# A windowed-attention and mixture-of-experts layer: the row maximum over 48 keys per half block, interleaved keys and queries, and the scatters one step later

## The chip, the cores and the metric

The kernel runs on one core of a Trainium2 chip. The time is the device time of one execution in microseconds (us), and the median of several executions is compared. A profiled execution gives the trace from which the rows below are read.

## The reference, cut to what matters

The input is 16 sequences of 512 tokens with 128 features. The layer is `x + attention(layernorm(x))`, then `x + moe(layernorm(x))`.

- Attention has 16 query heads of 8 features and 4 key/value heads, so 4 query heads share a key head. Queries and keys are RMS-normalised and rotated; each query sees itself and the 31 tokens before it (a window of 32). After the softmax and the values come a 2 by 2 mixing of neighbouring heads and an output projection.

```python
mask = (pos[:, None] >= pos[None, :]) & (pos[:, None] - pos[None, :] < 32)
scores = jnp.where(mask, einsum('bhqd,bhkd->bhqk', q, k_full) * scale, finfo.min)
att = softmax(scores);  y = einsum('bhqk,bhkd->bhqd', att, v_full)
```

- The second half routes each token to 2 of 8 experts (a router matmul, two maxima, gates) and adds the gated expert outputs.

## The kernel before, in words

Everything is float32 except masks. The 8192 tokens are 64 tiles of 128 (NT), four tiles to a sequence (TPS). The program of each engine is written out by hand as a loop over steps: in step `s` an engine does, for each stage with lag `L`, the work of tile `s - L`. The lags stand in one table (`L_XH` 5 to `L_SCAT` 27). Engines meet by semaphores alone. Steps 0 to 76 are the attention half; later steps are drained inside the loop over the 143 expert blocks (the second half).

In one step of the attention half:

- **PE** turns tiles (`transposes`), weighs the values (`weigh_values`, L599, 32 matmuls: four column groups of 32, one for each chunk of 32 queries), projects, multiplies by the router and by the output weights, turns the maxima (L698), and computes scores (`attend`, L640 to L653). A float32 matmul shows as two MATMULs with a weight load (LDWEIGHTS, engine PEld) each.
- `attend(s)` works on tile `a = s - 9` and on tile `b = s - 11`. Each tile has four chunks (CH) of 32 tokens, each on its own 32 rows of the array and in its own PSUM bank `chb[:, c]`. Columns 0 to 255 of a bank get the scores of `a` with queries on the partitions, which serve for the maximum alone. Columns 256 to 511 get the scores of `b` with keys on the partitions, less the maximum, which serve for the exponentials. One matmul over all 512 columns writes the masks first.
- **DVE** takes the row maximum of the scores of `a` in two halves (`largest`, L953, each over two chunks of 256 columns), normalises `y` once PE has weighed the values (`rec`, L1000), turns queries and keys (L1018, 32 by 32 blocks, into `qk`), applies the rotation (L1045, semaphore `t12_ok`), and does the router's small steps. Once in four steps, at the end of a step with `s % 4 == 3`, it writes the destination rows of a sequence (`slot_numbers`, L936, semaphore `slot_ok`).
- **ACT** takes the exponentials of `b` in two halves (L436) and does copies and scalings between.
- **POOL** (GpSimd) adds and scales the rotated queries and keys (`t3` L1324/L1325, `tq` L1340/L1343), and issues two indirect DMAs for each tile that scatter its normalised rows to the experts' places (L1314): one between `t3` and `tq`, one after `tq`. The first waits for `slot_ok` of its sequence. With `L_SCAT` 27 the first tile of a sequence is scattered in the very step at whose end DVE writes its destinations.
- **SP** issues the plain DMAs, among them the shifted keys (`qk` to `qk`, keys of the chunk before) and the values into `vext`.

In `qk`, `mx`, `pT` and `vext` the order of 128 rows or columns is (head, token) before: 32 tokens of one head side by side.

Of the kernel before, what the change touches and what calls it, by code (L numbers as in the profile page):

```python
# [15 lines left out]
P = 128  # L16
# [4 lines left out]
CH = P // WIN  # L21
TPS = SEQ // P
NT = SEQS * TPS
TOK = SEQS * SEQ
QF, KF = HEADS * HD, KV * HD
RF = QF + KF
# [28 lines left out]
(L_TY, L_XN2, L_TX2, L_RT, L_RANK, L_SCAT) = (14, 19, 20, 20, 23, 27)  # L55
# [5 lines left out]
MEM = 8  # L61
# [83 lines left out]
def kernel_body(nc, x, w_proj, rope, gain, wo_self, wo_pair, mix_self, mix_pair, w_router,  # L145
                w_gu, w_dn, ident_in, eyes_in, masks_in, selg_in, tri_in, region_in, cells_in, out):
# [7 lines left out]
    with ExitStack() as ctx:  # L154
# [16 lines left out]
        eyes, masks = sb("eyes", [P, P], BF16), sb("masks", [P, 3, 4 * P], BF16)  # L171
        selg, selr = sb("selg", [P, P]), sb("selr", [P, P], F32R)
        tri = sb("tri", [P, 2, P], BF16)
# [96 lines left out]
        for_mask = ((eyes, eyes_in), (masks, masks_in), (selg, selg_in))  # L270
# [21 lines left out]
        def _(sp):  # L292
# [13 lines left out]
            def step(s):  # L306
                q = group(s, 1)
                if q is not None and q + 4 < SEQS:
                    sp.wait_ge(ln1_stats, (TPS + 1) * (q + 1))
                    load_x(q + 4)  # L310

                q = group(s, L_XT + 1)
                if q is not None:
                    sp.wait_ge(v_ok, (q + 1) * TPS)
                    sp.dma_start(v_dram[q * SEQ:(q + 1) * SEQ, :].rearrange("(t p) f -> p t f", p=P),
                                 vtok[:, q % 2 * TPS:(q % 2 + 1) * TPS, :]).then_inc(v_saved, 16)

                t = tile(s, L_TR)
                if t is not None:
                    r = t % 8  # L320
                    sp.wait_ge(tr_ok, t + 1)
                    sp.dma_start(qk[WIN:P, r, 2 * P:3 * P], qk[0:P - WIN, r, P:2 * P]).then_inc(kp_in[r], 16)
                    if t % TPS:
                        sp.dma_start(qk[0:WIN, r, 2 * P:3 * P], qk[P - WIN:P, r - 1, P:2 * P]).then_inc(kp_in[r], 16)

                q = group(s, L_XT + 2)
                if q is not None:
                    sp.wait_ge(v_saved, (q + 1) * 16)
                    wait(sp, pv_done, (q - 1) * TPS)
                    src = v_dram[q * SEQ:(q + 1) * SEQ, :].rearrange("(t c k) f -> k t c f", c=CH, k=WIN)  # L330
                    for g in range(KV):
                        sp.dma_start(vext[g * WIN:(g + 1) * WIN, q % 2 * TPS:(q % 2 + 1) * TPS, :,
                                          g * HD:(g + 1) * HD],
                                     src[:, :, :, g * HD:(g + 1) * HD]).then_inc(v_in, 16)
# [226 lines left out]
        def _(pe):  # L561
# [21 lines left out]
            def weigh_values(t):  # L583


                pe.wait_ge(exp_ok, 2 * t + 2)
                pe.wait_ge(v_in, (t // TPS + 1) * KV * 16)
                wait(pe, y_ok, t)
                for j, half in ((j, half) for j in range(J) for half in range(2)):
                    for c in range(CH):  # L590
                        first = t % TPS == 0 and c == 0
                        if half == 1 and first:
                            continue
                        if half == 0:
# [3 lines left out]
                        at, row, col = half * P + j * WIN, c * WIN, j * VX  # L598
# [24 lines left out]
            def attend(s):  # L623
# [9 lines left out]
                lo, hi = 0 if a is not None else 2 * P, 4 * P if b is not None else 2 * P  # L633
                for c in range(CH):
                    form = 0
                    if c == 0 and a is not None and a % TPS == 0:
                        form = 1
                    if c == 0 and b is not None and b % TPS == 0:
                        form = 2
                    last = nc.tensor.matmul(chb[:, c, lo:hi], eyes[rows[c], :], masks[rows[c], form, lo:hi],  # L640
                                            start=True, stop=False, skip_group_check=True)
                if a is not None:
                    for c in range(CH):
                        last = nc.tensor.matmul(chb[:, c, 0:2 * P], qk[rows[c], a % 8, 0:P], qk[rows[c], a % 8, P:3 * P],  # L644
                                                start=False, stop=(b is None), skip_group_check=True)
                if b is not None:
# [4 lines left out]
                    for half in range(2):  # L651
                        for c in range(CH):
                            last = nc.tensor.matmul(chb[:, c, (2 + half) * P:(3 + half) * P],  # L653
                                                    qk[rows[c], b % 8, (1 + half) * P:(2 + half) * P],
                                                    qk[rows[c], b % 8, 0:P],
                                                    start=False, stop=(half == 1), skip_group_check=True)
# [123 lines left out]
        def _(dve):  # L780
# [524 lines left out]
        def _(pool):  # L1305
            nc.gpsimd.memset(vext[:, :, :, :], 0.0).then_inc(ones_ok, 1)
            pool.wait_ge(ones_ok, 1)
            for g in range(KV):
                nc.gpsimd.memset(vext[g * WIN:(g + 1) * WIN, :, :, KF + g], 1.0).then_inc(c_mem, 1)
            nc.gpsimd.memset(qk[0:WIN, :, 2 * P:3 * P], 0.0).then_inc(c_mem, 1)  # L1310
# [115 lines left out]
def _constants():  # L1426
# [13 lines left out]
    for prev_s, prev_t in ((old, old.T), (none, old.T), (old, none)):  # L1440
        forms.append(np.concatenate([np.tile(m, (1, 4)) for m in (cur, prev_s, cur.T, prev_t)], 1))
    selg = np.zeros((CH, WIN, KV, WIN))
    for g in range(KV):
        selg[:, g, g] = 1
# [10 lines left out]
        "eyes_in": np.tile(np.eye(WIN), (CH, 4)).astype(bfloat16),  # L1455
        "masks_in": np.tile(np.stack(forms, 1), (CH, 1, 1)).astype(bfloat16),
        "selg_in": selg.reshape(P, P).astype(f),
        "tri_in": np.stack([np.triu(np.ones((P, P)), 1), np.ones((P, P))], 1).astype(bfloat16),
# [21 lines left out]
```

## Time and profile before

| | |
|---|---|
| median of 3 runs | 698.6 us (692.74 to 700.0) |
| profiled execution, its own time | 695.95 us |
| its span from the first to the last instruction | 694.1 us |
| mean granted TensorE clock | 0.894 of full |
| PE busy / DVE busy / ACT busy / POOL busy | 534.8 / 423.2 / 370.4 / 344.2 us |

Busy times overlap, since the engines run side by side; a matmul's end in the trace is modelled. A row of the timeline gives the start, the duration, the engine, the line of the kernel, the operation, output and inputs, and in brackets the idle time of the engine before it and what ended it.

### The profile page before, as it was taken

To read this page: it belongs to the slowest core of one execution; us is meant where nothing else is said; L and a number is where in the kernel's file an instruction comes from. 1 tells how busy PE (TensorE), PEld (TensorE's weight loads), DVE (VectorE), ACT (ScalarE), POOL (GpSimd) and SP (SyncE) were. 2 spreads that over 40 slices of the span, in tenths; PEclk is the share of its full clock that TensorE was granted. 3 is DMA by queue.
4 is the path that set the end of the run, shared out by engine and by line. 5 is a ranking of instruction groups with operands and counts; after the bars stand their busy time and mean duration, and the time that the engine had idled before them with its cause. 6 is when DMAs were issued, how large, how long until landed. Compare 5 with 4: busy or idle time off the path is not lost.

```text
span 694.1 us, 25617 instructions
## 1 busy us (share of the span) xinstructions
PE 534.8 (77%) x8607; PEld 463.1 (67%) x8607; DVE 423.2 (61%) x1702; ACT 370.4 (53%) x1170; POOL 344.2 (50%) x536
## 2 busy tenths in 40 slices
PE   3789988888888888867476666987777787779781
PEld 1577776667667676645376566977677776769681
DVE  6688988889888889757533223644434344435444
ACT  4467766766666666634365333555444354446550
POOL 4223366666667766650533753244345444443454
PEclk9899999999999999977558798898989899989996
DMA  7333333332222222221212232243334334344343
GB/s 210 74 68 73 74 92 84 82 82 54 63 66 52 55 49 51 49 55 36 71 48 73 77 85 69 81 111 104 105 106 111 97 104 110 96 113 114 109 107 99
DMA packets 126319, 58.31 MB, mean 84 GB/s; under 512 B 54000, under 2 KB 121712, under 8 KB 126192
## 3 DMA queue, kind: packets, MB, share of 16 engines
q1 hardware_dynamic: 117424, 38.99, 22.4%
q0 software_dynamic: 8192, 16.79, 8.8%
q8 instruction: 73, 1.20, 0.8%
q10 hardware_dynamic: 576, 0.88, 0.4%
q14 instruction: 54, 0.44, 0.2%
HBM read 28.11 MB, written 24.58 MB: 76 GB/s over the span
## 4 chain that ended last, share of the span: by engine, by line
PE 36%; issue 11%; another core or an unknown queue 2%; DVE 1%; ACT 1%; DMA 0%; ACTq 0%; POOLq 0%; POOL 0%; DVEq 0%
PE chb L741 20%; PE pp L766 6%; PE pv L766 6%; PE tp L758 3%; PE pm L684 0%; ACT sil L526 0%; DMA ga<-expert_out,row_all 0%; PE tp L579 0%; DVE yb L1274 0%; POOLq L154 0%; POOL ga L1376 0%; ACT L555 0%; DVE acc L1280 0%; ACTq L540 0%
## 5 line engine op out<-in xcount | busy, mean ns | idle before, releaser
L1376 POOL DMA_INDIRECT ga<-expert_out,row_all x128 | 121.5, 950 | 163.1 <-DMA expert_out<-yb 65.2
L1314 POOL DMA_INDIRECT expert_in<-xn,slot_r x128 | 126.6, 989 | 118.7 <-DVE slot_r L936 93.7
L741 PE MATMUL chb<-xbT,wcur 128*128 128x128 f32 x1144 | 171.3, 299 | 0.0
L741 PEld LDWEIGHTS chb<-xbT,wcur 128*128 128x128 f32 x1144 | 159.7, 216 | 0.0
L1267 DVE TENSOR_TENSOR hT<-sil,chb 128x256 f32<-128x256 f32 x143 | 60.0, 420 | 141.2 <-ACT sil L526 79.1
L526 ACT ACTIVATE sil<-chb 128x256 f32<-128x256 f32 x143 | 54.8, 383 | 160.9 <-remote 77.7
L436 ACT ACTIVATE pT<-chb 128x512 f32<-128x512 f32 x128 | 76.9, 601 | 77.1 <-PE chb L653 62.8
L758 PE MATMUL tp<-ident,xb 128*128 128x128 f32 x143 | 44.3, 310 | 67.5 <-issue 61.9
L953 DVE TENSOR_REDUCE mx<-chb 128x8 f32<-128x512 f32 x128 | 86.1, 680 | 12.1 <-PE chb L653 11.6
L543 ACT COPY wcur<-wgu 128x512 f32 x143 | 89.8, 628 | 5.6 <-issue 4.9
L599 PE MATMUL pv<-vext,pT 128*32 128x36 f32 x3968 | 66.8, 204 | 27.6 <-issue 24.8
L599 PEld LDWEIGHTS pv<-vext,pT 128*32 128x32 f32 x3968 | 52.2, 111 | 44.2 <-issue 41.2
L758 PEld LDWEIGHTS tp<-ident,xb 128*128 128x128 f32 x143 | 23.2, 162 | 72.1 <-issue 71.9
L766 PE MATMUL pp<-wdn,hT 128*128 x288 | 51.4, 306 | 3.8 <-DVE yb L1274 2.2
L766 PE MATMUL pv<-wdn,hT 128*128 x284 | 51.7, 311 | 2.2 <-issue 1.4
L1340 POOL TENSOR_TENSOR tq<-t,rr 128x128 f32<-128x128 f32 x64 | 26.8, 418 | 48.5 <-issue 44.1
L675 PE MATMUL pp<-wp,xyT 128*128 128x192 f32 x128 | 41.0, 404 | 11.2 <-ACT xyT L449 7.0
L766 PEld LDWEIGHTS pp<-wdn,hT 128*128 128x128 f32 x288 | 42.5, 212 | 8.5 <-issue 8.2
L766 PEld LDWEIGHTS pv<-wdn,hT 128*128 128x128 f32 x284 | 42.9, 217 | 6.3 <-issue 6.2
L644 PE MATMUL chb<-qk 32*128 32x256 f32 x512 | 42.7, 406 | 0.0
L1274 DVE COPY yb<-pv 128x128 f32<-128x128 f32 x71 | 20.3, 286 | 36.7 <-remote 18.6
L653 PE MATMUL chb<-qk 32*128 32x128 f32 x1024 | 42.3, 279 | 0.0
(141 smaller groups left out, 1052.3 us busy)
## 6 DMA issues: line engine op xcount, KB each, us to landing
xb<-expert_in SPq DMA_DIRECT2D x143, 64.0 KB
expert_out<-yb SPq DMA_DIRECT2D x71, 128.0 KB
xa<-x SPq DMA_DIRECT2D x16, 256.0 KB
out<-oo SPq DMA_DIRECT2D x31, 128.0 KB
qk<-qk SPq DMA_DIRECT2D x64, 48.0 KB, 2.1
wgu<-w_gu SPq DMA_DIRECT2D x16, 128.0 KB
expert_in<-xn,slot_r POOLq DMA_INDIRECT x128
ga<-expert_out,row_all POOLq DMA_INDIRECT x128
```

The source lines that it names most:

```text
L436: nc.scalar.activation(pT[:, t % 4, two, :], chb[:, two, 2 * P:4 * P], ACT.Exp).then_inc(exp_ok, 1)
L526: nc.scalar.activation(sil[:, b % 2, :], chb[:, b % 4, 0:FF], ACT.Silu).then_inc(sil_ok, 1)
L543: nc.scalar.copy(wcur[:, b % 3, :], wgu[:, e, :]).then_inc(wcur_ok, 1)
L599: last = nc.tensor.matmul(pv[row:row + WIN, col:col + VX], pT[:, t % 4, c, at:at + WIN], values, start=(half == 0), stop=(half == 1 or first),
L644: last = nc.tensor.matmul(chb[:, c, 0:2 * P], qk[rows[c], a % 8, 0:P], qk[rows[c], a % 8, P:3 * P], start=False, stop=(b is None), skip_gr ...
L741: last = nc.tensor.matmul(chb[:, b % 4, n * P:(n + 1) * P], wcur[:, b % 3, n * P:(n + 1) * P], xbT[:, b % 4, :], start=True, stop=True)
L758: nc.tensor.transpose(tp[:, 0:P], xb[:, b % U, :], ident[:, :]).then_inc(bt_done, 1)
L766: last = nc.tensor.matmul(dn_ps[b % 2][:, 0:DIM], hT[:, b % 4, k * P:(k + 1) * P], wdn[:, e, k, :], start=(k == 0), stop=(k == 1))
L953: nc.vector.tensor_reduce(mx[:, t % 4, 2 * pair:2 * pair + 2, 0:KV], src, AX.XY, ALU.max, negate=True).then_inc(max_ok, 1)
L1267: nc.vector.tensor_tensor(hT[:, b % 4, :], sil[:, b % 2, :], chb[:, b % 4, FF:2 * FF], ALU.mult).then_inc(hT_ok, 1)
L1314: nc.gpsimd.indirect_dma_start(xs_dram, bass.IndirectOffsetOnAxis(ap=slot_r[:, q % 4, 2 * v + k:2 * v + k + 1], axis=0), xn2[:, t % 16, :] ...
L1376: nc.gpsimd.indirect_dma_start(ga[:, t % 8, j, :], None, ys_dram[0:blocks * P, :], bass.IndirectOffsetOnAxis(ap=row_all[:, t, j:j + 1], ax ...
```

## The change

1. **Scores for the maximum.** The rows of a chunk are now ordered token first (query or key, then head: 4 heads of one token side by side). The 32 queries of a chunk fall into two halves of 16, that is 64 partitions. A half needs 48 of the 64 keys: the 32 before its chunk's middle and its own 16, which in the new order are 192 columns side by side. So each chunk gets two matmuls of 64 stationary columns and 192 moving columns, at two column positions of the array, and the masks of `a` likewise; the masks of `b` keep one matmul of 256 columns. The mask table shrinks from three forms to two.
2. **The maximum** reads 192 columns of a bank, and takes, for each of 4 heads, every fourth column.
3. **Layouts that follow from it.** DVE's block transpose writes each block's 32 columns four apart; the stationary operand of the value matmuls takes every fourth column of `pT`; `vext` is filled by DMA at every fourth partition; the ones in `vext` come from a small constant (`owner`) that POOL copies once its constants have landed, in place of four memsets (`MEM` 8 to 5).
4. **`L_SCAT` 27 to 28**: every scatter moves one step back in POOL's program, so there is one more drained step.

```diff
-(L_TY, L_XN2, L_TX2, L_RT, L_RANK, L_SCAT) = (14, 19, 20, 20, 23, 27)
+(L_TY, L_XN2, L_TX2, L_RT, L_RANK, L_SCAT) = (14, 19, 20, 20, 23, 28)
+HALF = WIN // 2
+SEG, NEAR = KV * HALF, 3 * KV * HALF
+A_Q, A_PREV, A_CUR = 0, P, 2 * P
...
-                                                pT[:, t % 4, c, at:at + WIN], values,
+                                                pT[:, t % 4, c, at:(half + 1) * P:J], values,
...
-                for c in range(CH):
...
-                    last = nc.tensor.matmul(chb[:, c, lo:hi], eyes[rows[c], :], masks[rows[c], form, lo:hi],
-                                            start=True, stop=False, skip_group_check=True)
+                halves = [(c, h, slice(h * SEG, (h + 1) * SEG)) for c in range(CH) for h in range(2)]
+                if b is not None:
+                    for c in range(CH):
+                        form = 1 if c == 0 and b % TPS == 0 else 0
+                        last = nc.tensor.matmul(chb[:, c, 2 * P:4 * P], eyes[rows[c], :], masks[rows[c], form, 2 * P:4 * P],
+                                                start=True, stop=False, skip_group_check=True)
                 if a is not None:
-                    for c in range(CH):
-                        last = nc.tensor.matmul(chb[:, c, 0:2 * P], qk[rows[c], a % 8, 0:P], qk[rows[c], a % 8, P:3 * P],
-                                                start=False, stop=(b is None), skip_group_check=True)
+                    for c, h, own in halves:
+                        form = 1 if c == 0 and a % TPS == 0 else 0
+                        nc.tensor.matmul(chb[own, c, 0:NEAR], eyes[rows[c], own], masks[rows[c], form, h * SEG:h * SEG + NEAR],
+                                         start=(b is None), stop=False, tile_position=(c * WIN, h * SEG),
+                                         skip_group_check=True)
+                    for c, h, own in halves:
+                        at = A_PREV + h * SEG
+                        last = nc.tensor.matmul(chb[own, c, 0:NEAR], qk[rows[c], a % 8, A_Q + h * SEG:A_Q + (h + 1) * SEG],
+                                                qk[rows[c], a % 8, at:at + NEAR],
+                                                start=False, stop=(b is None), tile_position=(c * WIN, h * SEG),
+                                                skip_group_check=True)
...
-                src = chb[:, 2 * pair:2 * pair + 2, 0:2 * P].rearrange("p c (h g k) -> p c g h k", h=2, g=KV)
-                nc.vector.tensor_reduce(mx[:, t % 4, 2 * pair:2 * pair + 2, 0:KV], src, AX.XY, ALU.max,
+                src = chb[:, 2 * pair:2 * pair + 2, 0:NEAR].rearrange("p c (k g) -> p c g k", g=KV)
+                nc.vector.tensor_reduce(mx[:, t % 4, 2 * pair:2 * pair + 2, 0:KV], src, AX.X, ALU.max,
                                         negate=True).then_inc(max_ok, 1)
...
-                    nc.vector.transpose(qk[:, t % 8, 0:2 * P], tq[:, t % 4, 0:2 * P]).then_inc(tr_ok, 1)
+                    turned = qk[:, t % 8, :].rearrange("p (a z) -> p a z", a=3)[:, 0:3:2, :]
+                    nc.vector.transpose(turned.rearrange("p a (q i) -> p a i q", i=KV),
+                                        tq[:, t % 4, 0:2 * P].rearrange("p (a i q) -> p a i q", a=2, q=WIN))\
+                      .then_inc(tr_ok, 1)
...
-            for g in range(KV):
-                nc.gpsimd.memset(vext[g * WIN:(g + 1) * WIN, :, :, KF + g], 1.0).then_inc(c_mem, 1)
+            pool.wait_ge(c_mask, len(for_mask) * 16)
+            nc.gpsimd.tensor_copy(vext[:, :, :, KF:].rearrange("p t c g -> p (t c) g"),
+                                  owner[:, :].unsqueeze(1).to_broadcast([P, 8 * CH, KV])).then_inc(c_mem, 1)
```

On PE, one step of the attention half from the turned maxima (`mx`) to the next step's transposes; `chb<-masks,eyes` writes masks, `chb<-qk` scores, `chb<-stm,selr` the subtracted maximum. Before:

```order
L698 MATMUL tp<-ident,mx 128x128
L640 MATMUL chb<-masks,eyes 128x512 x4
L644 MATMUL chb<-qk 128x256 x4
L648 MATMUL chb<-stm,selr 128x256 x4
L653 MATMUL chb<-qk 128x128 x8
```

With the change the same stretch has two rows more:

```order
L705 MATMUL tp<-ident,mx 128x128
L640 MATMUL chb<-masks,eyes 128x256 x4
L645 MATMUL chb<-masks,eyes 64x192 x8
L650 MATMUL chb<-qk 64x192 x8
L656 MATMUL chb<-stm,selr 128x256 x4
L661 MATMUL chb<-qk 128x128 x8
```

The mask row was split and eight plus eight matmuls of 64 partitions by 192 columns stand where four of 128 by 256 stood.

On POOL, the last step without a scatter and the first one with it (`t<-t` is the sum, `tq<-t,rr` the scaling; in brackets the semaphores waited for). Before:

```order
L1324 TENSOR_TENSOR t<-t 128x80 [waits t12_ok]
L1325 TENSOR_TENSOR t<-t 128x80
L1314 DMA expert_in<-xn,slot_r 131072x128 [waits slot_ok]
L1340 TENSOR_TENSOR tq<-t,rr 128x2x16x4 [waits tr_ok,rms_ok,t3_ok]
L1343 TENSOR_TENSOR tq<-t,rr 128x2x4x4
L1314 DMA expert_in<-xn,slot_r 131072x128
```

With the change that step has no scatter, and the next one has the first:

```order
L1335 TENSOR_TENSOR t<-t 128x80 [waits t12_ok]
L1336 TENSOR_TENSOR t<-t 128x80
L1351 TENSOR_TENSOR tq<-t,rr 128x2x16x4 [waits tr_ok,rms_ok,t3_ok]
L1354 TENSOR_TENSOR tq<-t,rr 128x2x4x4
L1335 TENSOR_TENSOR t<-t 128x80 [waits t12_ok]
L1336 TENSOR_TENSOR t<-t 128x80
L1325 DMA expert_in<-xn,slot_r 131072x128 [waits slot_ok]
L1351 TENSOR_TENSOR tq<-t,rr 128x2x16x4 [waits tr_ok,rms_ok,t3_ok]
```

All 128 scatters are moved back by one step's four tensor operations, so the one that waits for `slot_ok` stands in the step after the one in which DVE gives it.

## Rows read from the trace of the kernel before

**Rows 1.** The page's first line.

```profile
span 694.1 us, 25617 instructions
```

**Rows 2.** Busy us of PE, PEld, DVE, ACT, POOL by stretch (instructions); clock, DMA, GB/s.

```profile
40.00:90.00 50.00, 45.35 (x1306) 37.67 (x1292) 45.56 (x181) 37.75 (x138) 15.27 (x48) 1.00 0.35 74
100.00:300.00 200.00, 169.59 (x4307) 137.68 (x4311) 168.01 (x752) 130.34 (x457) 135.66 (x249) 0.98 0.28 63
```

**Rows 3.** Waits, 100 to 300 us: engine, line, releaser: us, times, longest.

```profile
POOL expert_in L1314 <- DVE slot_r L936: 45.5, 10, 5.2
ACT pT L436 <- PE chb L653: 39.0, 39, 2.0
PEld pv L599 <- issue: 29.3, 84, 1.3
DVE rec L1000 <- PE pv L599: 21.6, 23, 2.3
```

**Rows 4.** Timeline of DVE: the first maximum of steps.

```profile
203.81 0.69 DVE L953 TENSOR_REDUCE mx<-chb 128x8 f32<-128x512 f32 x1
207.90 0.67 DVE L953 TENSOR_REDUCE mx<-chb 128x8 f32<-128x512 f32 x1
...
223.20 0.68 DVE L953 TENSOR_REDUCE mx<-chb 128x8 f32<-128x512 f32 x1
...
227.27 0.67 DVE L953 TENSOR_REDUCE mx<-chb 128x8 f32<-128x512 f32 x1
```

**Rows 5.** Timeline of POOL: scatters.

```profile
202.34 1.01 POOL L1314 DMA_INDIRECT expert_in<-xn,slot_r  x1 [0.16 <-issue]
208.33 0.98 POOL L1314 DMA_INDIRECT expert_in<-xn,slot_r  x1 [4.28 <-DVE slot_r L936]
...
217.49 1.01 POOL L1314 DMA_INDIRECT expert_in<-xn,slot_r  x1 [0.16 <-issue]
```

**Rows 6.** Timeline of PE and ACT at the end of the scores, two steps.

```profile
202.38 0.61 PE L653 MATMUL chb<-qk 32*128 32x128 f32 x16
203.81 0.60 ACT L436 ACTIVATE pT<-chb 128x512 f32<-128x512 f32 x1 [1.01 <-PE chb L653]
206.97 0.63 PE L653 MATMUL chb<-qk 32*128 32x128 f32 x16
207.66 0.60 ACT L436 ACTIVATE pT<-chb 128x512 f32<-128x512 f32 x1 [0.98 <-PE chb L653]
```

**Rows 7.** Timeline of PE and PEld: the value matmuls, and the entry into the scores.

```profile
301.01 0.77 PE L599 MATMUL pv<-vext,pT 128*32 128x36 f32 x64
217.89 0.51 PE L599 MATMUL pv<-vext,pT 128*32 128x36 f32 x33
218.88 0.53 PE L599 MATMUL pv<-vext,pT 128*32 128x36 f32 x31 [0.48 <-issue]
201.60 0.10 PEld L640 LDWEIGHTS chb<-masks,eyes 32*128 32x128 bf16 x4 [0.17 <-issue]
```

**Rows 8.** Groups of instructions, 100 to 300 us: busy us, mean ns; idle before.

```profile
L953 DVE TENSOR_REDUCE mx<-chb 128x8 f32<-128x512 f32 x82 | 55.7, 679 | 6.0 <-PE chb L653 5.7
L599 PEld LDWEIGHTS pv<-vext,pT 128*32 128x32 f32 x2544 | 34.9, 109 | 29.9 <-issue 29.3
L653 PE MATMUL chb<-qk 32*128 32x128 f32 x648 | 26.6, 275 | 0.0
L644 PE MATMUL chb<-qk 32*128 32x256 f32 x328 | 26.4, 393 | 0.0
L653 PEld LDWEIGHTS chb<-qk 32*128 32x128 f32 x652 | 23.8, 193 | 1.0
L1018 DVE STREAM_TRANSPOSE qk<-tq 128x256 f32<-128x256 f32 x41 | 17.7, 431 | 0.2 <-POOL tq L1343 0.2
L1060 DVE TENSOR_REDUCE ss<-sq 128x20 f32<-128x160 f32 x41 | 12.1, 295 | 0.0
```

**Rows 9.** Timeline of POOL: its first work on a tile.

```profile
10.07 0.35 POOL L1324 TENSOR_TENSOR t<-t 128x80 f32<-128x80 f32 x1 [6.46 <-DVE t L1045]
```

More of the change, by code:

```diff
@@ L60 @@
 C_FIRST = 36
-MEM = 8
+MEM = 5
 S_MOE = NT + L_PV
@@ L145, in kernel_body @@
 def kernel_body(nc, x, w_proj, rope, gain, wo_self, wo_pair, mix_self, mix_pair, w_router,
-                w_gu, w_dn, ident_in, eyes_in, masks_in, selg_in, tri_in, region_in, cells_in, out):
+                w_gu, w_dn, ident_in, eyes_in, masks_in, selg_in, owner_in, tri_in, region_in, cells_in, out):
     xs_dram = nc.dram_tensor("expert_in", (BASE * P, DIM), F32, kind="Internal").ap()
@@ L170, in kernel_body @@
         ident = sb("ident", [P, P])
-        eyes, masks = sb("eyes", [P, P], BF16), sb("masks", [P, 3, 4 * P], BF16)
+        eyes, masks = sb("eyes", [P, P], BF16), sb("masks", [P, 2, 4 * P], BF16)
         selg, selr = sb("selg", [P, P]), sb("selr", [P, P], F32R)
+        owner = sb("owner", [P, KV])
         tri = sb("tri", [P, 2, P], BF16)
@@ L269, in kernel_body @@
         for_rope = ((tab, rope), (gn, gain))
-        for_mask = ((eyes, eyes_in), (masks, masks_in), (selg, selg_in))
+        for_mask = ((eyes, eyes_in), (masks, masks_in), (selg, selg_in), (owner, owner_in))
         for_out = ((wos, wo_self), (wop, wo_pair), (mixs, mix_self), (mixp, mix_pair))
@@ L321, in step @@
                     sp.wait_ge(tr_ok, t + 1)
[L322 removed]
+                    sp.dma_start(qk[WIN:P, r, A_PREV:A_PREV + P], qk[0:P - WIN, r, A_CUR:A_CUR + P]).then_inc(kp_in[r], 16)
                     if t % TPS:
[L324 removed]
+                        sp.dma_start(qk[0:WIN, r, A_PREV:A_PREV + P], qk[P - WIN:P, r - 1, A_CUR:A_CUR + P]).then_inc(kp_in[r], 16)
                 q = group(s, L_XT + 2)
@@ L597, in weigh_values @@
                             values = vext[:, t % 8, c - 1, :] if c else vext[:, t % 8 - 1, CH - 1, :]
-                        at, row, col = half * P + j * WIN, c * WIN, j * VX
+                        at, row, col = half * P + j, c * WIN, j * VX
                         last = nc.tensor.matmul(pv[row:row + WIN, col:col + VX],
-                                                pT[:, t % 4, c, at:at + WIN], values,
+                                                pT[:, t % 4, c, at:(half + 1) * P:J], values,
                                                 start=(half == 0), stop=(half == 1 or first),
@@ L632, in attend @@
                 rows = [slice(c * WIN, (c + 1) * WIN) for c in range(CH)]
-                lo, hi = 0 if a is not None else 2 * P, 4 * P if b is not None else 2 * P
-                for c in range(CH):
[L635 to L639, printed above, removed]
-                    last = nc.tensor.matmul(chb[:, c, lo:hi], eyes[rows[c], :], masks[rows[c], form, lo:hi],
-                                            start=True, stop=False, skip_group_check=True)
-                if a is not None:
-                    for c in range(CH):
-                        last = nc.tensor.matmul(chb[:, c, 0:2 * P], qk[rows[c], a % 8, 0:P], qk[rows[c], a % 8, P:3 * P],
-                                                start=False, stop=(b is None), skip_group_check=True)
+                halves = [(c, h, slice(h * SEG, (h + 1) * SEG)) for c in range(CH) for h in range(2)]
[4 more added lines that the diff above has]
+                                                start=True, stop=False, skip_group_check=True)
+                if a is not None:
+                    for c, h, own in halves:
[9 more added lines that the diff above has]
+                                                skip_group_check=True)
                 if b is not None:
@@ L650, in attend @@
                                          start=False, stop=False, skip_group_check=True)
-                    for half in range(2):
+                    for half, at in enumerate((A_CUR, A_PREV)):
                         for c in range(CH):
                             last = nc.tensor.matmul(chb[:, c, (2 + half) * P:(3 + half) * P],
-                                                    qk[rows[c], b % 8, (1 + half) * P:(2 + half) * P],
-                                                    qk[rows[c], b % 8, 0:P],
+                                                    qk[rows[c], b % 8, at:at + P], qk[rows[c], b % 8, A_Q:A_Q + P],
                                                     start=False, stop=(half == 1), skip_group_check=True)
@@ L1439, in _constants @@
     forms = []
-    for prev_s, prev_t in ((old, old.T), (none, old.T), (old, none)):
-        forms.append(np.concatenate([np.tile(m, (1, 4)) for m in (cur, prev_s, cur.T, prev_t)], 1))
-    selg = np.zeros((CH, WIN, KV, WIN))
+    for prev in (old, none):
+        forms.append(np.concatenate([np.repeat(m, 4, 1) for m in (prev, cur, cur.T, prev.T)], 1))
+    selg = np.zeros((CH, WIN, WIN, KV))
+    owner = np.zeros((WIN, KV, KV))
     for g in range(KV):
-        selg[:, g, g] = 1
+        selg[:, g, :, g] = 1
+        owner[:, g, g] = 1
     cell_e = np.tile(np.arange(EXP), GROUPS[1][1])
@@ L1454, in _constants @@
         "ident_in": np.eye(P, dtype=f),
-        "eyes_in": np.tile(np.eye(WIN), (CH, 4)).astype(bfloat16),
+        "eyes_in": np.tile(np.repeat(np.eye(WIN), 4, 1), (CH, 1)).astype(bfloat16),
         "masks_in": np.tile(np.stack(forms, 1), (CH, 1, 1)).astype(bfloat16),
         "selg_in": selg.reshape(P, P).astype(f),
+        "owner_in": owner.reshape(P, KV).astype(f),
         "tri_in": np.stack([np.triu(np.ones((P, P)), 1), np.ones((P, P))], 1).astype(bfloat16),
```

5 lines of the change are left out of this document (2 added, 3 removed).

## The prediction

> **What bounds the kernel now.** The change touches the attention half alone, so I looked at the busy times by stretch first. From 100 to 300 us, DVE is busy 168.01 of 200 us and PE 169.59 [rows 2]; the 82 maxima there [rows 8] are 41 steps, so a step takes 200 / 41 = 4.88 us and DVE works 4.10 us of it. Before the scatters begin, from 40 to 90 us, both are busy 91% (45.56 and 45.35 of 50) [rows 2]. No single engine is full, so the next view is the waits. ACT waits 39.0 us for the end of the scores, DVE waits 21.6 us for the weighed values, PE's weight loads lose 29.3 us to "issue" inside the value matmuls, and POOL waits 45.5 us in 10 long waits for `slot_r` [rows 3]. POOL's wait harms nobody directly; what it does is seen in the timeline.
>
> The starts of the first maximum give the length of single steps. The step at 203.81 lasts 4.09 us, and the one at 223.20 lasts 4.07 us. The three between, 207.90 to 223.20, last 15.30 us, or 5.10 each [rows 4]. The short ones are those in which POOL stands in its wait for `slot_r`: no scatter is issued from 203.35 to 208.33 [rows 5]. They last as long as DVE's work, so DVE sets them. In the long ones POOL works off eight scatters. How a scatter costs time is seen at the end of the scores. The matmuls that start at 206.97 with no scatter running are followed by ACT 0.69 us later; those that start at 202.38 are followed 1.43 us later, at 203.81, and the scatter of 202.34 to 203.35 lies over their end [rows 5, 6]. The value matmuls that begin at 217.89 stop after 33 and go on at 218.88, and the scatter of 217.49 to 218.50 lies over the gap; without one all 64 take 0.77 us [rows 5, 7]. So PE's results are held until about 0.4 us after the end of a scatter that falls on them. The price: 15.30 - 3 x 4.08 = 3.06 us for the eight scatters of a group, 0.38 us each.
>
> **The maximum.** A reduction of 512 elements takes 679 ns and one of 160 takes 295 [rows 8]: (679 - 295) / 352 = 1.09 ns for an element. 128 elements less save 0.14 us in each of two, 0.28 us in a step. No row shows a reduction over every fourth element of PSUM. Low end 0.28 us gained; high end, if a strided element takes twice as long (384 x 2.18 + 121 = 958 ns by the same line), 0.56 us lost. I take the gain, since the nearest row is the same operation on the same tile.
>
> **The turned queries and keys** keep their 256 elements a partition (431 ns, [rows 8]), written four apart. Bounds: nothing, or at twice the time per element 0.28 us. Taken: nothing. The shifted-key copies and the values' DMAs keep their sizes and their places on SP.
>
> **PE's scores.** A pass over 256 columns takes 393 ns and over 128 columns 275 [rows 8], 0.92 ns for a column. The scores of `a` have two passes, each 64 columns shorter: -0.12 us if both halves of a chunk run side by side, as the four column groups of the value matmuls must (64 of them in 0.77 us where each takes 36 columns twice over). If the halves ran in turn, two passes of 384 columns in place of 256 cost +0.24 us, and the mask another +0.1. The masks together lose 64 columns, some -0.03 us. Then the form of the array changes: 32 by 128, 32 by 64, and back. An entry into another form shows as 0.17 us of issue before L640 [rows 7]; two more make +0.34 us. Sum: -0.12 - 0.03 + 0.34 = +0.2 us a step; bounds -0.15 (changes free) and +0.7 (halves in turn).
>
> The Trainium skill speaks against the change here: TensorEngine Tiling (Array Packing), section Tiling Modes, says that changing the tiling mode, and not just the tile, drains TensorE. The 0.17 us of rows 7 agrees. By it the +0.34 us stands; without it PE would come out 0.15 us shorter, and the total about 5 us lower.
>
> **The value matmuls** load every fourth column of `pT`. No row shows that. A load of 32 columns takes 109 ns and one of 128 takes 193 [rows 8], so 0.88 ns for a column, and 64 loads fit into 0.77 us only because four column groups load at once. Low end: no change. High end: the four loads take turns, 128 x 0.88 = 0.11 us for each of 16 rounds, 1.8 us in all, +1.0 us a step. I take no change, as the load is hidden behind the matmuls now, and keep the high end as a rival.
>
> **The scatters.** Moved one step back, the scatter that opens a group finds `slot_ok` given, so POOL no longer stands for 4.3 us and then works off a queue: each step, the formerly free one too, gets two scatters. What is queued behind them on POOL, `tq`, comes earlier by up to the wait. `t12_ok` opens POOL's step and `rms_ok` its second half, so the scatters take a fixed place in the step. The number and size of scatters stay, and I keep their price, 2 x 0.38 = 0.76 us a step. When the tiles run out, POOL still issues the scatters of the last sequences as fast as slots come, so the transition to the experts stays; the extra drained step holds POOL work alone.
>
> **The start.** POOL now waits for constants before it opens. It was idle for 6.46 us before its first tile at 10.07 us [rows 9]; the new copy fits or costs at most about 1 us, which later slack absorbs. Taken: nothing.
>
> **The sum.** With scatters, a step is now 19.39 / 4 = 4.85 us [rows 4]. Then: 4.08 - 0.28 + 0.76 = 4.56 while DVE sets the step. PE has some slack in such a step but not in all; I count half of its 0.2: 4.66. That is -0.19 us in each of about 44 steps (91 to 304 us at 4.85): -8.4 us. In the 18 steps before, DVE's -0.28 meets PE's +0.2 with both 91% busy: -0.1 each, -1.8 us. Together -10 us. The profiled execution took 695.95 us around its span of 694.1 [rows 1]; it lies 2.65 under the median of 698.6. -10 on it is 686; on the median, to which the result is held, 688. Own range of this case: if the price of a scatter halves with an even spread and PE has slack everywhere, 4.18 a step, -30 and -5, 664; if only a third comes, 695.
>
> **The rivals.**
> - *The place of the scatters takes the gain.* POOL's second scatter follows `rms_ok`, which ACT gives some 2 us into the step; `tq` takes about 0.7 us, so it runs at about 3 to 4 us, just where the scores end. Then the end of scores is held in each step as at 202.38 [rows 6], DVE is early for nothing, and the former short step is gone: 4.85 stays, 696 (690 to 701). For it: the example is just of this kind. Against: that step lasted less than the mean.
> - *The loads of the value matmuls take turns, and the kernel is slower.* The place is `weigh_values`, the price up to 1.0 us a step. It decides once the matmuls take over 0.5 us more than the 0.77, which is about PE's slack in a step that DVE sets (45 of 50 us busy means 0.35 us free of 3.85, and DVE gets 0.28 shorter). At 1.0 it is +0.5 + 0.1 over 4.56, so 5.16 us for 44 steps (+14) and +0.8 for 18 (+15): 727. The Trainium skill has the rule in SBUF — State Buffer, section Door 1: 16-byte lines, at least two hits on a line for full speed, and a penalty for each access that goes to a new line; every fourth float32 is such an access. No row here reads a stationary operand so.
> - *The maximum over strided columns costs double*: +0.56 where -0.28 was counted, so 5.40 + 0.1 for 44 steps and +0.56 for 18: 698.6 + 29 + 10, 737.
>
> **How the numbers follow.** Gain as summed 0.47, held by the scatters 0.25, slower loads 0.18, slower maximum 0.07, something else 0.03. The predicted time is the first case's, 688 us. The range of 668 to 724 leaves out its lowest tail, nearly half of the slower loads and the slower maximum, 2 in 10. A measurement of this kernel can tell about 1% (7 us) from no change. Faster by over 1% takes most of the first case and little of the second: 0.44. Within 1%: 0.29. Slower by over 1%: 0.27.
>
> **What would show it.** The maximum of a pair at about 540 ns (958 tells against it). The value matmuls without a scatter at 0.77 us for 64 again, not 1.8. No long wait of POOL for `slot_r` between 100 and 300 us, and two scatters in each step. Steps alike, at 4.5 to 4.7 us, with no more steps of 4.1. The stretch L640 to L661 about 0.2 us longer than the 1.4 us it has now. ACT's wait for the end of the scores still there, as scatters fall on it. The prediction is wrong if steps are alike but as long as before, or if PE is never idle and DVE waits for the values in each step.

## The result: 4.8% slower, and where the time went

The median is 728.6 us. Against ten runs of the kernel before, with a median of 696.2, the ratio is 1.0476 (95% interval 1.0433 to 1.0519). The forecast was 688 with a range up to 724; it was wrong in size and sign. The profiled execution after has the first line

```profile
span 728.5 us, 27650 instructions
```

where rows 1 had 694.1 us and 25617. The attention half holds most of it. The 19th tile's first maximum starts at 94.29 us (before at 90.76), the 63rd tile's at 328.93 (before at 305.60), so the 44 steps with scatters between them last 5.33 us each instead of 4.88: +19.8 of the 34.4 us of span. Of the rest, 3.5 us lie before them, 5.6 between the second of these maxima and the last scatter (420.74, before 391.84), and 5.5 behind it, where the program is the same and the traces of this case differ by up to 12.5 us.

```profile
94.29 0.55 DVE L960 TENSOR_REDUCE mx<-chb 128x8 f32<-128x384 f32 x1
...
328.93 0.55 DVE L960 TENSOR_REDUCE mx<-chb 128x8 f32<-128x384 f32 x1
```

This mean step of 44 is the measure used below; each is worked out from the same two starts of its trace. Single steps, to be read against rows 4:

```profile
201.36 0.56 DVE L960 TENSOR_REDUCE mx<-chb 128x8 f32<-128x384 f32 x1 [0.71 <-PE chb L661]
...
207.88 0.56 DVE L960 TENSOR_REDUCE mx<-chb 128x8 f32<-128x384 f32 x1 [1.54 <-PE chb L661]
...
212.52 0.56 DVE L960 TENSOR_REDUCE mx<-chb 128x8 f32<-128x384 f32 x1
...
218.92 0.56 DVE L960 TENSOR_REDUCE mx<-chb 128x8 f32<-128x384 f32 x1 [1.59 <-PE chb L661]
```

Steps of 6.52, 4.64 and 6.40 us: none of 4.1 is left (the 44 steps take 4.56 to 7.11), and DVE now stands idle ahead of its maximum, waiting for PE. The busy times and the waits from 100 to 300 us, answering to rows 2 and 3, say the same:

```profile
100.00:300.00 200.00, 182.95 (x4582) 140.85 (x4575) 155.00 (x696) 120.57 (x428) 123.00 (x226) 1.00 0.27 60
```

```profile
ACT pT L439 <- PE chb L661: 64.5, 37, 2.8
...
PEld pv L602 <- issue: 25.7, 86, 0.8
DVE mx L960 <- PE chb L661: 21.5, 26, 1.7
DVE rec L1007 <- PE pv L602: 20.1, 28, 1.2
...
PEld chb L656 <- issue: 10.3, 37, 0.3
```

The 200 us hold 41 steps of 4.88 before and 37.5 of 5.33 now. So DVE works 4.1 us a step in both kernels (168.01 / 41 and 155.00 / 37.5): its work did not get shorter. PE works 4.88 us a step instead of 4.14. The wait of POOL for `slot_r` [rows 3] is gone. The groups that answer to rows 8 (100 to 300 us):

```profile
L602 PEld LDWEIGHTS pv<-vext,pT 128*32 128x32 f32 x2344 | 52.3, 154 | 27.2 <-issue 25.7
...
L960 DVE TENSOR_REDUCE mx<-chb 128x8 f32<-128x384 f32 x76 | 42.2, 556 | 22.2 <-PE chb L661 21.5 <-issue 0.4
...
L1026 DVE STREAM_TRANSPOSE qk<-tq 128x256 f32<-128x256 f32 x38 | 24.1, 635 | 0.2 <-issue 0.2
```

Two maxima are 0.25 us shorter (556 ns for 679) and the turn is 0.20 longer (635 for 431), which is why DVE gains next to nothing.

PE's own work is best read where no scatter runs, to be compared with rows 7. First the changed kernel, then one step of the kernel before with the same stretch of the scores:

```profile
58.08 1.19 PE L602 MATMUL pv<-vext,pT 128*32 128x36 f32 x64
...
60.40 0.29 PE L640 MATMUL chb<-masks,eyes 32*128 32x256 bf16 x4
60.62 0.29 PE L645 MATMUL chb<-masks,eyes 32*64 32x192 bf16 x8
60.73 0.51 PE L650 MATMUL chb<-qk 32*64 32x192 f32 x16
61.17 0.39 PE L656 MATMUL chb<-stm,selr 32*128 32x256 f32 x4
61.39 0.61 PE L661 MATMUL chb<-qk 32*128 32x128 f32 x16
61.93 0.33 PE L576 MATMUL tp<-ident,xh 128*128 128x128 f32 x1
```

```profile
58.76 0.33 PE L573 MATMUL tp<-ident,xh 128*128 128x128 f32 x1
...
61.02 0.40 PE L640 MATMUL chb<-masks,eyes 32*128 32x512 bf16 x4
...
62.33 0.33 PE L573 MATMUL tp<-ident,xh 128*128 128x128 f32 x1
```

The value matmuls take 1.19 us instead of 0.77 (+0.42), masks and scores 61.93 - 60.40 = 1.53 instead of 1.31 (+0.22). The split also turns 32 pairs of matmul and weight load into 48. Under a scatter both groups stall (matmuls of PE and scatters of POOL):

```profile
200.58 1.05 PE L602 MATMUL pv<-vext,pT 128*32 128x36 f32 x29
...
201.33 0.99 POOL L1325 DMA_INDIRECT expert_in<-xn,slot_r  x1 [0.16 <-issue]
...
202.07 0.33 PE L602 MATMUL pv<-vext,pT 128*32 128x36 f32 x4 [0.43 <-issue]
...
202.82 0.73 PE L602 MATMUL pv<-vext,pT 128*32 128x36 f32 x31 [0.42 <-issue]
...
204.60 1.01 POOL L1325 DMA_INDIRECT expert_in<-xn,slot_r  x1 [0.16 <-issue]
...
205.54 1.16 PE L661 MATMUL chb<-qk 32*128 32x128 f32 x16
```

Here one scatter costs the value matmuls two gaps of 0.4 us, and the next stretches the last scores from 0.61 to 1.16. Over the steps from 100 to 300 us the value matmuls take 2.25 us in the mean, so 1.06 of stalls; the last scores, counted to the transposes behind them, take 0.69 instead of 0.54, and in most steps they do not stall.

### The profile page after: what moved, and what is told of

It reads as the page before. It is cut to its first block, busy times and chain, and to the rows that moved or that the text cites. A ratio compares the mean times of both kernels' runs of the same rounds, so it can differ in the third digit from the quotient of the medians.

```text
span 728.5 us, 27650 instructions
## 1 busy us (share of the span) xinstructions
PE 575.0 (79%) x9623; PEld 481.4 (66%) x9623; DVE 423.4 (58%) x1702; ACT 369.5 (51%) x1170; POOL 344.7 (47%) x533
## 4 chain that ended last, share of the span: by engine, by line
PE 76%; issue 16%; ACT 3%; another core or an unknown queue 2%; DVE 1%; DMA 1%; POOL 0%; POOLq 0%; ACTq 0%; DVEq 0%
PE chb L748 20%; PE pv L602 11%; PE chb L661 7%; PE pp L773 6%; PE pv L773 5%; PE pp L682 5%; PE tp L765 3%; PE chb L650 3%; PE chb L656 3%; PE pm L610 3%; PE chb L640 2%; PE chb L645 2%; PE tp L576 2%; PE pm L691 1%
## 5 line engine op out<-in xcount | busy, mean ns | idle before, releaser
L748 PE MATMUL chb<-xbT,wcur 128*128 128x128 f32 x1144 | 168.4, 296 | 0.0
L748 PEld LDWEIGHTS chb<-xbT,wcur 128*128 128x128 f32 x1144 | 156.5, 212 | 0.1
L602 PE MATMUL pv<-vext,pT 128*32 128x36 f32 x3968 | 99.7, 232 | 28.3 <-issue 23.8
L602 PEld LDWEIGHTS pv<-vext,pT 128*32 128x32 f32 x3968 | 83.9, 155 | 47.5 <-issue 41.9
L960 DVE TENSOR_REDUCE mx<-chb 128x8 f32<-128x384 f32 x128 | 70.7, 555 | 33.2 <-PE chb L661 31.7
L661 PE MATMUL chb<-qk 32*128 32x128 f32 x1024 | 47.1, 282 | 1.1 <-issue 0.8
L1007 DVE RECIPROCAL rec<-pv 128x16 f32<-128x16 f32 x64 | 16.4, 256 | 48.4 <-PE pv L602 41.3
L661 PEld LDWEIGHTS chb<-qk 32*128 32x128 f32 x1024 | 40.7, 194 | 2.7 <-issue 2.1
```

The lines of the kernel that those rows point to most:

```text
L602: last = nc.tensor.matmul(pv[row:row + WIN, col:col + VX], pT[:, t % 4, c, at:(half + 1) * P:J], values, start=(half == 0), stop=(half == ...
L748: last = nc.tensor.matmul(chb[:, b % 4, n * P:(n + 1) * P], wcur[:, b % 3, n * P:(n + 1) * P], xbT[:, b % 4, :], start=True, stop=True)
```

## The experiments

Ratios are to the kernel before, run beside each kernel, with a 95% interval; "step" is the mean of the 44 steps (4.88 before, 5.33 changed).

| kernel | ratio | step, us |
|---|---|---|
| before, L_SCAT 28 | 1.002 (0.998 to 1.006) | 4.77 |
| changed, L_SCAT 27 | 1.060 (1.052 to 1.068) | 5.47 |
| changed, plain loads of pT | 1.028 (1.020 to 1.037) | 5.10 |
| before, strided loads of pT | 1.008 (1.004 to 1.013) | 4.94 |
| changed, whole scores | 1.012 (1.000 to 1.025) | 4.94 |
| changed, whole scores, plain loads | 1.003 (0.997 to 1.008) | 4.82 |
| changed, plain turn | 1.037 (1.027 to 1.047) | 5.40 |
| changed, third scatter | 1.215 (1.199 to 1.230) | 7.69 |
| before, 28, both scatters after tq | 1.080 (1.071 to 1.088) | 6.07 |
| before, 28, first scatter after the values | 0.979 (0.971 to 0.986) | 4.58 |
| before, 28, shorter maximum | 0.997 (0.989 to 1.005) | 4.78 |
| changed, both scatters after the values | 1.043 (1.035 to 1.050) | 5.51 |
| **before, 28, both scatters after the values** | **0.949 (0.941 to 0.957)** | 4.25 |
| the same, shorter maximum | 0.950 (0.945 to 0.956) | 4.24 |
| the same, 16 matmuls more | 1.017 (1.009 to 1.025) | 5.08 |
| changed, both after the values, whole scores | 0.975 (0.967 to 0.983) | 4.53 |
| before, 27, both after the values | 1.014 (1.008 to 1.019) | 5.15 |

### The two parts apart

```diff
-20, 20, 23, 27)      # kernel before
+20, 20, 23, 28)
```

> The kernel before with the scatters one step later and nothing else (L_SCAT 28). Theory L (PE became the bound of every step: the strided weight loads of the value matmuls cost 0.42 us a step, the split scores 0.22): the scatter move alone changes little, 690 to 700 us; no 4.1 us steps, the steps even at about 4.8. Rival S (the scatters in their new place hold PE twice in each step, whatever the layout): most of the loss is here, 712 to 722 us, steps at about 5.3.

The changed kernel with 28 set back to 27:

> The changed kernel with L_SCAT back at 27: the layout alone. Theory L: nearly the whole loss is here, 718 to 730 us; the step in which POOL waits for slot_r lasts about 4.3 us, PE's own work, and no longer DVE's 4.1. Rival S: the loss is mostly gone, 698 to 707 us.

Theory L holds, S falls: the move alone changes nothing that can be measured, and the layout alone costs 6.0%, more than the whole change. In this layout the move takes 1.2% back.

### The loads and the split scores

```diff
-pT[:, t % 4, c, at:(half + 1) * P:J], values     # changed kernel; the fourth kernel has the reverse in before
+pT[:, t % 4, c, at:at + WIN], values
```

> The changed kernel, but each value matmul loads 32 columns of pT side by side instead of every fourth (it weighs the values with the wrong queries' columns; all else as it was). Theory L: the 64 value matmuls take 0.77 us again instead of 1.19, a step with scatters falls from 5.3 to about 4.9, total 702 to 710 us. Rival S: the matmuls get shorter but the scatters still set the step, 718 to 728 us. If the loads are not slow for their stride, the 1.19 us stay and so does the time.

> The kernel before, but each value matmul loads every fourth column of pT (the wrong queries' columns; all else as it was). Theory L: the value matmuls take 1.19 us for 64 instead of 0.77; the steps that DVE sets at 4.1 stay, those with scatters grow by 0.3 to 0.4, total 706 to 718 us. Rival S: within 1% of before, 692 to 703 us.

With plain loads one load takes 109 ns again and the 64 matmuls 0.77 us; put into the kernel before, the stride brings them to

```profile
L599 PEld LDWEIGHTS pv<-vext,pT 128*32 128x32 f32 x2544 | 53.7, 155 | 26.7 <-issue 25.8
```

and 1.19 us. So the price is the stride's. It is worth 1.95% in the changed kernel but 0.8% in the one before, less than L expected (700 us, in the range of S): there the short steps stay at 4.09 us, as they were. In the changed kernel the 0.42 us taken off shorten a step by 0.23 alone, as the last scores then stall more (0.83 us in the mean for 0.69).

```diff
-for c, h, own in halves: ...  # 8 masks and 8 scores of 64 by 192
+for c in range(CH): ...       # masks of a and b in one; 4 scores of 128 by 256
```

> The changed kernel, but the masks and scores of a are not split: one matmul of 128 by 256 per chunk, as before; the maximum still reads the first 192 columns only (so for half of the queries it leaves out their nearest keys, which shifts the softmax and no more). Theory M (a step is PE's own work, 4.25 us in the changed kernel, plus 0.53 for each of its two scatters, 5.31 in all): the split costs PE 0.22 us a step, so 5.09, over 62 steps -14: 711 to 720 us. Rival R (PE's entries into other array forms lie beside other work): 724 us or more.

> As the one with whole scores, and the value matmuls load 32 columns of pT side by side (the wrong queries' columns). Theory M: PE's own work falls by 0.64 to 3.6 us, a step with scatters to 4.7, total 684 to 697 us, within 1% of the kernel before. Rival R: something else of the layout, such as the slower turning of queries and keys or the DMAs into strided partitions, holds the rest: 703 us or more.

Whole scores give back 3.5%, some 25 us, where M expected 14: the step falls by 0.39 us, not 0.22, since the stall of the last scores goes too (0.54 us in the mean for 0.69). Both together are level with before, as M said.

```diff
-nc.vector.transpose(turned.rearrange("p a (q i) -> p a i q", i=KV), ...
+nc.vector.transpose(turned, ...
```

> The changed kernel, but DVE's transpose writes its 32 by 32 blocks side by side instead of four apart (queries and keys then stand in the wrong order under the masks). Theory M: the transpose takes 0.43 us again instead of 0.64, and the total stays, 722 to 733 us, since DVE does not set the step. Rival R: the 0.2 us a step come back, 12 us, 713 to 719 us.

The turn takes 432 ns instead of 635, and the steps get no shorter (5.40). The ratio is 1% lower with overlapping intervals, so a few us elsewhere remain possible.

### What a scatter costs

```diff
 scatter(out_t, 1)
+scatter(out_t, 1, spare_dram)
```

> The changed kernel with a third scatter per tile, the second once more into a spare tensor that nobody reads. POOL's own step becomes some 0.7 + 0.65 + 3 x 1.16 = 4.8 us, still under the 5.31 of a step. Theory M: each scatter holds PE, so steps of 5.31 + 0.53 = 5.84, over 44 steps +23, and more while the last scatters drain: 745 to 770 us. Rival: what the scatters cost comes from their order and waits, and POOL has room: 735 us or less.

At 852.7 us it lies beyond both forecasts, and it gives no price, because the granted clock did not stay: 1.00 from 40 to 90 us, and then

```profile
100.00:300.00 200.00, 179.69 (x3225) 132.36 (x3223) 108.54 (x490) 87.18 (x302) 110.66 (x184) 0.67 0.22 54
```

0.67 is a mix of the levels of 2.4 and 1.2 GHz: from 140 to 180 us, for one, it is 0.50.

```diff
-scatter(out_t, 0)       # between t3 and tq
 ...
+scatter(out_t, 0)       # after tq, ahead of scatter(out_t, 1)
```

> The kernel before with the scatters one step later and both of them after tq, none between t3 and tq. Theory P (a scatter costs only where it lies over the value matmuls or the last scores, as two stalls of PE of 0.4 to 0.5 us): the first scatter falls on masks and scores and costs nothing, the second reaches the next value matmuls with its later stall; steps of 4.4 instead of 4.77, total 676 to 688 us. Theory M (0.53 us for a scatter wherever it lies): as with the scatters one step later alone, 690 to 698 us.

```diff
+wait(pool, pv_done, upto(s, L_PV))
 scatter(out_t, 0)
```

> The kernel before with the scatters one step later, and the first of a step waits until PE has weighed the values of that step (a wait on pv_done ahead of it). Theory P: the 64 value matmuls take 0.77 us again with no stall inside, steps of about 4.45, total 676 to 688 us. Theory M: 690 to 698 us. If tq behind the scatter becomes what DVE and the next scores wait for: 700 us or more.

Theory M falls: the same scatters, in the same step, cost 1.30 us a step more or 0.20 less by their place alone. P's rule fits, but with the first scatter after the values these still take 1.24 us in the mean and not 0.77, as the second one reaches them, and its forecast for the late pair was wrong by its sign: the pair runs from 204.94 and from 206.26, over value matmuls that begin at 205.88 and stop three times:

```profile
205.88 0.33 PE L599 MATMUL pv<-vext,pT 128*32 128x36 f32 x15
206.41 0.19 PE L599 MATMUL pv<-vext,pT 128*32 128x36 f32 x1 [0.21 <-issue]
207.14 0.25 PE L599 MATMUL pv<-vext,pT 128*32 128x36 f32 x3 [0.53 <-issue]
207.88 0.67 PE L599 MATMUL pv<-vext,pT 128*32 128x36 f32 x45 [0.50 <-issue]
```

```diff
+src = src[:, :, :, :, 0:24]      # kernel before with 28
```

> The kernel before with the scatters one step later and each row maximum over 24 of every 32 keys (384 elements instead of 512, no other layout; it leaves out a quarter of the keys in the maximum, which shifts the softmax and no more). What was forecast (DVE sets the step, so its 0.28 us come off): steps of 4.5, total 675 to 684 us. Theory M (PE's own work and two scatters set the step): DVE only waits longer, 689 to 698 us.

The maximum takes 547 ns, and nothing follows, though DVE's work does get shorter here: the forecast's gain has no place to appear.

### The scatters in their best place, with both layouts

```diff
+wait(pool, pv_done, upto(s, L_PV))
 scatter(out_t, 0)
+scatter(out_t, 1)       # and none after tq
```

> The kernel before with the scatters one step later, both behind the value matmuls of the step (a wait on pv_done) and ahead of tq. Theory P: they lie over projections, masks and first scores and are done some 2.4 us after the value matmuls; no stall is left in these, steps of 4.2 to 4.4 instead of 4.55 with only the first so placed, total 662 to 674 us. Against it: tq comes 1.2 us later, and if the next scores then wait for the turned queries, 680 us or more.

> The changed kernel with both scatters of a step behind PE's value matmuls of that step (a wait on pv_done) and ahead of tq. Theory P (stalls only where a scatter lies over the value matmuls or the end of the scores; else a step is the longer of PE's own work, 4.21 us, and DVE's): steps of about 4.4 instead of 5.33, total 680 to 692 us, so that most of the loss was strided loads and split scores under scatters. Rival Q (the layout's 0.64 us a step stay whatever the scatters do): some 40 us above the kernel before with the same place of the scatters, 700 us or more.

> As the kernel with both scatters behind the value matmuls, and each row maximum over 24 of every 32 keys (384 elements; a quarter of the keys is left out of the maximum, which shifts the softmax and no more). With the stalls gone DVE sets the step at about 4.1, so its 0.28 us count at last: 0.1 to 0.25 us a step less than without, total 5 to 14 us lower. If PE still sets the step: no difference, within 3 us.

The kernel before gains 5.1% (666.3 us beside 701.4) and beats both; the changed one gains next to nothing, and P's forecast for it fails (731.8 us for 680 to 692, 65 above the kernel before with the same places). Its value matmuls are clean at 1.20 us now, and the stall has moved into the last scores:

```profile
201.76 1.00 POOL L1325 DMA_INDIRECT expert_in<-xn,slot_r  x1 [2.11 <-PE pv L602]
201.81 0.28 PE L691 MATMUL pm<-wr,xyT 128*128 128x8 f32 x2
...
201.95 0.47 PE L610 MATMUL pm<-wo,xyT 128*128 128x128 f32 x2
...
203.44 0.39 PE L661 MATMUL chb<-qk 32*128 32x128 f32 x8
...
203.99 0.36 PE L661 MATMUL chb<-qk 32*128 32x128 f32 x1 [0.16 <-issue]
...
204.94 0.59 PE L661 MATMUL chb<-qk 32*128 32x128 f32 x7 [0.59 <-issue]
```

From 203.44 to the transposes at 205.47 they take 2.03 us, as against 0.54 undisturbed. Between the start of the first scatter and the stall run 2 + 2 + 1 + 4 + 8 + 16 + 4 + 8 = 45 pairs of matmul and weight load (L691, L610, L705, then the five groups of masks and scores). In the layout before, the scores end 16 pairs earlier, so this point lies beyond them. The shorter maximum is again worth nothing: DVE is busy 191.9 of 200 us without it, nearly full, and 184.9 with it, at the same step, so something else sets a bound of the same length. What holds the step at 4.24 then was not settled.

Number or narrow form? The last kernels tell:

```diff
-masks: one matmul of 512 columns a chunk;  stm: one of 256     # before, both scatters after the values
+masks: two of 256;  stm: four of 64
```

> The kernel with both scatters behind the value matmuls (before's layout), but the masks of a chunk are written by two matmuls instead of one and the subtracted maximum by four of 64 columns instead of one of 256: 16 matmuls more in a step, as many as the split scores add, with the same columns in all and the same form of the array. Theory N (what a scatter interrupts is PE's supply of instructions: some 45 pairs of matmul and weight load run on after the scatters begin, and the scores that come later stall): the last scores take 1.2 to 1.8 us instead of 0.54, steps of 5.0 or more, total 695 to 720 us. Rival F (the stall comes with the narrow tiles of the split scores, not with their number): only 0.1 to 0.2 us of PE a step, 663 to 677 us.

```profile
201.83 1.01 POOL L1317 DMA_INDIRECT expert_in<-xn,slot_r  x1 [1.56 <-PE pv L599]
...
203.03 0.82 PE L651 MATMUL chb<-stm,selr 32*128 32x64 f32 x14
...
203.69 0.74 PE L656 MATMUL chb<-qk 32*128 32x128 f32 x5
...
204.79 0.69 PE L656 MATMUL chb<-qk 32*128 32x128 f32 x10 [0.36 <-issue]
```

Sixteen matmuls more, in the old form of the array, bring the stall back to the same place: the last scores run dry after 43 pairs (2 + 2 + 1 + 8 + 8 + 14 + 1 + 2 + 5). Counted in the same way for every first scatter of a step between 100 and 300 us, it is 42 to 48 pairs in the changed kernel (36 steps) and 41 to 46 in this one (40). The pieces cost more of their own than expected, about 0.47 us (masks to transposes take 1.78 us without scatters, from 76.54 to 78.32); the step grows by 0.83. So the number decides, with half of the growth the pieces' own. That it is the supply of instructions which is held, as N has it, is inferred from the waits being "issue"; no run shows it.

A fixed time after the scatter's start would be another reading, as these stalls begin 2.1 to 2.7 us after it in both kernels. The kernel before with L_SCAT 28 speaks against it:

```profile
201.25 0.98 POOL L1314 DMA_INDIRECT expert_in<-xn,slot_r  x1 [0.17 <-issue]
...
201.27 0.77 PE L599 MATMUL pv<-vext,pT 128*32 128x36 f32 x43
202.56 0.43 PE L599 MATMUL pv<-vext,pT 128*32 128x36 f32 x21 [0.51 <-issue]
```

Here too PE stops after 43 pairs, but 0.8 us after the start.

> The changed kernel with the masks and scores of a whole again, and both scatters behind the value matmuls; strided loads and the new order of rows stay (the maximum reads the first 192 columns). Theory N and rival F alike: no stall in the last scores, steps of 4.4 to 4.6, total 672 to 686 us, so that the split is what keeps the placed scatters from helping the changed kernel. If the strided loads are to blame for that: 700 us or more.

> The kernel before with both scatters behind the value matmuls, but L_SCAT left at 27: does the later step matter once they are placed? In each group of four steps the first scatter then waits for slot_r until the end of its step with tq behind it, so that step is longer: 672 to 690 us. If that wait is covered: as with 28, 661 to 671 us.

Whole scores bring the changed kernel from 1.043 to 0.975, so the split is what kept the placed scatters from helping it. With 27 the long wait for `slot_r` returns (42.2 us in 10 waits), with steps of 7.2 among those of 4.1, and at 704.8 us the kernel is slower than either forecast for it: placed scatters need the later step.

## Why the prediction was wrong, by its own steps

- **The maximum**: right in length, 556 ns against some 540; beside the 547 ns of the shorter maximum in the old layout, the strided reading of PSUM cost next to nothing. Wrong in worth: the two kernels with a shorter maximum in the old layout are level with those without.
- **The turned queries and keys**: taken at nothing, measured at 635 ns, +0.20 us, near the high bound of 0.28. It takes back most of the 0.25 us that the maxima save, so the -0.28 of the sum is some -0.05 for DVE as a whole. That matters little here: with the plain turn the steps are no shorter.
- **PE's scores**: +0.2 us forecast, +0.22 measured as own work. The Trainium skill, TensorEngine Tiling (Array Packing), section Tiling Modes, says that a change of mode drains TensorE; the trace agrees, with 0.28 us of issue in each step of the changed kernel where PE goes back from tiles of 32 by 64 to 32 by 128 (L656, 37 waits of together 10.3 us). What the forecast left out is the number of instructions, which brings stalls into the last scores: 0.15 us in the mean step of the changed kernel, 1.3 with both scatters behind the values (1.83 for 0.54).
- **The value matmuls**: this term failed. Taken at no change with +1.0 as the high end, they cost +0.42 in each step, as one load takes 155 ns for 109. The Trainium skill, SBUF — State Buffer, section Door 1: The DMA port swizzle, in its note on cachelines, has a penalty for each access that crosses to a new 16-byte line; the sign agrees, and the trace gives the size: 42% on a load, not a multiple.
- **The scatters**: two in each step and no wait for `slot_r` came as forecast, but not steps alike (4.56 to 7.11 us), and the move alone is level with before, as the forecast's own numbers had it (4.08 + 0.76 is 4.84, for 4.85). But the price of 0.38 each was put on DVE's step as if it were fixed. It falls on PE, and it hangs on what PE does then: 4.25 to 6.07 us a step for the same two scatters in the same layout.
- **The sum**: the step that failed first is "4.08 - 0.28 + 0.76 = 4.56 while DVE sets the step". In steps with scatters PE's own work and its stalls set the length: in the kernel before with 28, 3.57 us (58.76 to 62.33 without scatters) and 1.18 (its value matmuls take 1.95 us in the mean from 100 to 300 us, for 0.77), together 4.75 for the 4.77 measured. So nothing came off for DVE, and most of PE's +0.42 and +0.22 counted: 5.33 for 4.77. Before the scatters begin, a step went from 4.07 to 4.26 us, where the sum has -0.1. That DVE sets the short steps of 4.1 is not shown: they last as long as DVE works, but no kernel with 27 shortens the maximum in the old layout.
- **The rivals**: the slower loads named the right place and the rule, and their 727 lies by the result, but not for their reasons: the loads give 13.6 us (1.0476 to 1.0281), the split 25 (to 1.0122), both 31. That the scatters' place decides was the first rival's idea; it looked at the second scatter of a step, while the first, on the value matmuls, costs more (1.06 us of stalls in the mean, for 0.15). The slack of PE behind the 0.5 us threshold was worked out for a step of 3.85 us; those steps last 4.07. The maximum at double cost did not come.

## What to carry to other kernels

When two engines are both near 90% busy, a saving on one is worth what the other leaves; price an edit on the engine that gets longer first, and add up all that the edit does to the other one: here 0.25 us off the maxima and 0.20 on the turn. A stream of many short matmuls is sensitive to what POOL issues beside it: place indirect DMAs by a wait behind the burst of short matmuls, and count the matmuls that a split adds, not only their columns. Write a stationary operand so that it is read side by side.

## What the runs showed of the hardware

- After an indirect scatter of 128 rows (1.0 us on POOL) has begun, PE runs at most some 48 pairs of matmul and weight load and then stalls, if it gets through them quickly. In the kernel before with 28, 17 of 42 first scatters of a step between 100 and 300 us are followed by a stall after 38 to 43 pairs, 0.77 to 0.86 us after their start; most of the others by one after fewer, and in the changed kernel itself it is 35 or fewer. In the changed kernel with both scatters behind the values it is 42 to 48 pairs and 2.07 to 2.64 us. In the fastest kernel, where the 45th pair mostly starts over 2.5 us after the scatter, 35 of 48 bring no stall. So bursts of short matmuls stop, in one or two gaps of mostly 0.25 to 0.55 us, and groups of long ones pass. What part of PE's supply is held is not shown by any run. The Trainium skill, TensorE: Matmul & The Clock Gate, gives in the table at its head an engine queue depth of 64 for TensorE; by an estimate from that figure alone, at two instructions a pair, PE would run dry after 32 pairs, and the 42 to 48 counted in the changed kernel with both scatters behind the values do not agree.
- A third scatter a step took the granted clock from 1.00 to a mean of 0.67 between 100 and 300 us, with PE busy 180 of 200 us. It first fell between 100 and 101 us (0.89 there, 0.50 in the next us); from 98 to 100 us PE had run 21 matmuls. Why it fell is open.
